# How a unit's value sums are turned back to queries: products with a weighted table in place of transposes

## The chip, the cores and the metric

The kernel runs on the 8 cores of one Trainium2 chip; no core needs another's data. The time is that of the slowest core, in device microseconds, over whole executions. PE is TensorE, DVE is VectorE, ACT is ScalarE, POOL is GpSimd, SP is SyncE's DMA queue.

## The reference

One transformer layer on x of shape (4, 1024, 128): x + attention(layernorm(x)), and then x + FFN(layernorm(x)).

```python
qkv = einsum('bsd,ndh->bnsh', layernorm(x), W_qkv)        # 16 heads of 8 features
attn = softmax(q k^T / sqrt(8) + causal mask)
out = einsum('bnqk,bnkh->bnqh', attn, v).reshape(B, 128, S)   # (n,q,h) read again as (d,s)
x = x + einsum('bds,nhd->bsd', out, W_out)                # a sum of W_out over (n,h), per d
x = x + sigmoid(xr W_r) * (square(relu(xk W_k)) W_v)      # xr, xk mix a row and the row before it
```

In the attention's last line each output element is an attention output (regrouped by the reshape) times `w_sum`, a per-feature sum of W_out. Two cores share one batch row: each has 512 queries (8 tiles of 64) and all 1024 keys.

## The kernel before, in words

Everything is one program per engine, ordered by hand with semaphores. The heads come in 8 pairs of 9 chunks, which gives `STEPS` = 72 steps. At step n PE does these in order:

- `second(n)`: scores, keys on partitions, of chunk n (bf16 products on tiles of 128 rows by 64 columns of the array, the two halves e = 0, 1 of a bank side by side).
- `first_pass(f)`: scores, queries on partitions, for a later pair. DVE reduces them to maxima (`reduce_chunk`, `whole_max`).
- `events(n)`: at 7 steps (4, 11, 20, 29, 38, 47, 56) `transpose_max(p)` turns pair p's 24 columns of maxima in `shared`, one PSUM bank; ACT copies them out (`copy_max`, behind the exponential of the step after) and a DMA sets them into `qa`, where `second` of pair p reads them.
- then `values(u, k)` at the 20 steps of `SET_STEPS`: probabilities times values into the bank `acc`, on tiles of 32 columns.

ACT takes the exponential of each `second` (`probs`), POOL masks it (`affine_select`), and `values` waits for both. POOL also splits the maxima into three bf16 parts (`split_max`).

Four heads are a unit. When its five sets are summed, `acc` holds, on 32 partitions a head, 8 values' sums and the sum of probabilities, with 512 queries along the free axis. `read_acc(u)` on ACT copies it to `oT`, every query tile twice, in two halves of 512 columns. PE turns each half with 4 transposes of 128x128 in f32 (`transpose_out`, L1032) into `shared`, at the steps of `OUT_STEPS` counted from the unit's first step: 31 and 35 for unit 0, 49 and 53 for unit 1, 61 and 68 for unit 2. For unit 3 the halves go to `shared` and `bank2[1]` after the last step. DVE inverts the sums (`invert_sums`) and, a step later, multiplies (`normalise_out`, two products of 64 partitions a half) into `att`. For units 0 to 2 POOL multiplies by `w_sum` and adds to `x1`; for unit 3 DVE does.

All users of `shared` take turns: `wait_shared` lets PE write only after the one before has been read, by ACT for maxima, by DVE for OUT. After the last turn PE runs 22 idle products (`keep_warm(WARM[1], bank2[0])`, two passes each) while DVE, POOL and ACT make the second layernorm, and goes on with the FFN.

Of the kernel before, what the change touches and what calls it, by code (L numbers as in the profile page):

```python
# [23 lines left out]
BF16 = mybir.dt.bfloat16  # L24
ALU = mybir.AluOpType
# [6 lines left out]
P = 64  # L32
# [69 lines left out]
OUT_STEPS = ((31, 35), (31, 35), (25, 32))  # L102
# [45 lines left out]
for _u in range(UNITS - 1):  # L148
    for _half, _lag in enumerate(OUT_STEPS[_u]):
        assert 2 * CHUNKS * _u + _lag not in EVENTS  # L150
        EVENTS[2 * CHUNKS * _u + _lag] = f"OUT{_u}{_half}"
# [6 lines left out]
USES = ["W", "MAX0"] + [EVENTS[s] for s in sorted(EVENTS)] + [f"OUT{UNITS - 1}0"]  # L158
# [3 lines left out]
def build(nc, x_keys, x_own, x_before, w_qkv, w_rest, mu, key_rows, query_rows, sel, before_rows, consts, out):  # L162
    ctx = ExitStack()
    with ctx:
# [31 lines left out]
        oT = sb("oT", [128, T, 2, P])  # L196
        inv = sb("inv", [128, 2, 4, GH])
# [4 lines left out]
        max_parts = sb("max_parts", [128, 2, PARTS * T], BF16)  # L202
# [16 lines left out]
        cst = sb("cst", [128, 2 * 128 + 3 + P])  # L219
# [79 lines left out]
        weighted = sem("weighted")  # L299
        att_ready = sem("att_ready")  # L300
        joined = sem("joined")
        last_out_full = sem("last_out_full")
# [12 lines left out]
        later_own_in = cst[:, 259:259 + P]  # L315
        has_before = cst[:, 258:259]
# [13 lines left out]
        def wait_shared(eng, name):  # L330

            before = USES[:USE[name]]
            outs = sum(other.startswith("OUT") for other in before)
            eng.wait_ge(shared_read, len(before) - outs)
            if outs:
                eng.wait_ge(att_ready, 2 * outs)
# [80 lines left out]
        def _(pool):  # L417
# [34 lines left out]
            g.memset(part_max[:, :, :], LOW).then_inc(filled, 1)  # L452
            pool.wait_ge(rest_in, 5 * 16)
# [9 lines left out]
            pool.wait_ge(filled, 6)  # L463
# [4 lines left out]
            def set_up_values_before():  # L468

                pool.wait_ge(filled, 6)  # L470
# [25 lines left out]
            for n in range(STEPS):  # L496

                places = [at for *_, at in second_pass(n)]
                cols = probs[:, n % PSLOTS, :].rearrange("p (a c) -> p a c", c=P)
                cols = cols[:, 0:places[1] // P + 1:places[1] // P, :] if len(places) > 1 else cols[:, 0:1, :]  # L500
                pool.wait_ge(exp_done, n + 1)
                g.affine_select(out=cols, in_=cols, compare_op=ALU.is_ge, fill=0.0, base=OWN,  # L502
                                pattern=[[0, len(places)], [1, P]], channel_multiplier=-1).then_inc(masked, 1)
                if n in SPLIT_AFTER:
                    split_max(SPLIT_AFTER[n])
                if n == 40:
                    g.tensor_scalar(one_less_mu[:, :], mus[:, :], -1.0, 1.0, ALU.mult, ALU.add).then_inc(pool_setup, 1)
                elif n in (41, 42):
                    pool.wait_ge(pool_setup, 3)
                    mix_weights(n - 41)  # L510
                name = EVENTS.get(n - 3, "")
                if name.startswith("OUT") and name[-1] == "1":

                    u = int(name[3])
                    if u == 0:
                        pool.wait_ge(own_in, 16)
                        pool.wait_ge(shared_read, reads("W"))
                    pool.wait_ge(att_ready, 4 * (u + 1))
# [3 lines left out]
                    pool.wait_ge(weighted, u + 1)  # L522
                    g.tensor_tensor(x1[:, :, cols], att[:, :, cols], x1[:, :, cols], ALU.add).then_inc(joined, 1)
# [6 lines left out]
        def _(act):  # L530
# [59 lines left out]
            def read_acc(u):  # L590
                act.wait_ge(sets_done, SETS * (u + 1))
                if u:
                    act.wait_ge(shared_full, USE[f"OUT{u - 1}1"] + 1)
# [42 lines left out]
        def _(dve):  # L636
# [92 lines left out]
            def invert_sums(u, half, bank):  # L729
                got = bank[:, :].rearrange("p (j n c) -> p j n c", j=4, n=GH)  # L730
                v.reciprocal(inv[:, half, :, :], got[:, :, :, H]).then_inc(inv_ready, 1)  # L731

            def normalise_out(u, half, bank):

                dve.wait_ge(inv_ready, 2 * u + half + 1)
                got = bank[:, :].rearrange("p (j n c) -> p j n c", j=4, n=GH)
                for e in range(2):
                    rows = slice(P * e, P * e + P)
                    dst = att[rows, :, :].rearrange("p h (n j) -> p j n h", j=T)[:, 4 * half:4 * half + 4,
                                                                                   GH * u:GH * u + GH, :]  # L740
                    v.tensor_tensor(dst, got[rows, :, :, 4 * e:4 * e + 4],
                                    inv[rows, half, :, :].unsqueeze(3).broadcast_to([P, 4, GH, 4]),
                                    ALU.mult).then_inc(att_ready, 1)
# [43 lines left out]
            for n in range(STEPS):  # L787
                for f in FP_AT[n]:
                    first_pass_read(f)
                name = EVENTS.get(n - 1, "")  # L790
                if name.startswith("OUT"):
                    normalise_out(int(name[3]), int(name[4]), shared)
                name = EVENTS.get(n, "")
                if name.startswith("OUT"):
                    dve.wait_ge(shared_full, USE[name] + 1)
                    invert_sums(int(name[3]), int(name[4]), shared)
# [14 lines left out]
            dve.wait_ge(shared_full, USE[f"OUT{u}0"] + 1)  # L811
            invert_sums(u, 0, shared)
            dve.wait_ge(last_out_full, 1)
            invert_sums(u, 1, bank2[1])
            normalise_out(u, 0, shared)
            normalise_out(u, 1, bank2[1])
            dve.wait_ge(att_ready, 4 * UNITS)
            v.tensor_tensor(att[:, :, cols], att[:, :, cols], w_sum[:, cols].unsqueeze(1).broadcast_to([128, 4, 32]),
                            ALU.mult).then_inc(weighted, 1)
            dve.wait_ge(weighted, UNITS)  # L820
# [34 lines left out]
        def _(pe):  # L855
# [48 lines left out]
            def first_pass(f):  # L904
# [20 lines left out]
                if ends:  # L925

                    if f < CHUNKS:
                        pe.wait_ge(filled, 4)
# [84 lines left out]
            def values(u, k):  # L1013
# [3 lines left out]
                if k == 0 and u:  # L1017
                    pe.wait_ge(acc_read, 2 * u)
                elif k == 0:
                    wait_before(pe, "out")  # L1020
# [37 lines left out]
            def events(n):  # L1058
# [4 lines left out]
                elif name:  # L1063
                    u, half = int(name[3]), int(name[4])
                    wait_shared(pe, name)
                    pe.wait_ge(acc_read, 2 * u + half + 1)
                    transpose_out(half, shared).then_inc(shared_full, 1)
# [15 lines left out]
            pe.wait_ge(acc_read, 2 * u + 1)  # L1083
            wait_shared(pe, f"OUT{u}0")
            transpose_out(0, shared).then_inc(shared_full, 1)
            pe.wait_ge(acc_read, 2 * u + 2)
            transpose_out(1, bank2[1]).then_inc(last_out_full, 1)
# [112 lines left out]
```

## Time and profile before

| | before |
|---|---|
| median of 3 runs | 116.36 us (116.33 to 116.66) |
| the profiled execution | 117.02 us, span 114.3 us on its slowest core |
| spans of the 8 cores | 113.7 to 114.3 us |
| busy: PE, DVE, ACT, POOL | 100.0, 78.0, 58.6, 49.6 us |
| granted TensorE clock | 0.994 to 0.997 of full speed |

The span is from the first to the last instruction of a core; 2.7 us of the profiled execution lie around it. The busy time of PE is a sum of pipelined matmuls. Times below are microseconds from the span's start.

### The profile page before, as it was taken

What the parts mean: (1) busy time and instruction counts of PE and PEld (TensorE: products, weight loads), DVE (VectorE), ACT (ScalarE), POOL (GpSimd) and SP (SyncE); (2) the same over time, 40 slices, a digit from 0 to 9 for tenths busy, and PEclk for the clock granted to TensorE, in tenths of its full rate; (3) what the DMA queues carried; (4) which work ended last, traced back from release to release, by engine and by line L of the source; (5) the groups of instructions that cost most, each with busy time, mean ns of one, the idle gap of its engine ahead of it and who ended that gap; (6) DMA issues with size and microseconds to landing.
All of it is one profiled execution on the core that took longest, in us unless ns stands there. A gap on an engine that the chain in (4) does not pass through costs nothing.

```text
span 114.3 us, 2840 instructions; the slowest of 8 cores (113.7 to 114.3 us)
## 1 busy us (share of the span) xinstructions
PE 100.0 (87%) x1071; PEld 60.6 (53%) x1071; DVE 78.0 (68%) x197; ACT 58.6 (51%) x115; POOL 49.6 (43%) x140
## 2 busy tenths in 40 slices
PE   4998996897688997999978999978999889798970
PEld 4996562273145753544643644644644534498850
DVE  5695597995799779887796699794941302384551
ACT  4013562523337556766686556694667985301530
POOL 6659289934002425235353355653356343505000
PEclk9999999999999999999999999999999999999997
DMA  2891334444343422000000000000000000000002
GB/s 87 183 270 56 61 76 148 128 142 140 62 106 94 116 58 91 7 1 0 8 3 1 1 6 0 2 0 8 0 0 6 5 0 0 6 0 0 0 0 92
DMA packets 4598, 5.61 MB, mean 49 GB/s; under 512 B 1154, under 2 KB 2930, under 8 KB 4586
## 3 DMA queue, kind: packets, MB, share of 16 engines
q1 hardware_dynamic: 4532, 5.44, 17.8%
q8 instruction: 8, 0.13, 0.5%
q14 instruction: 4, 0.03, 0.1%
q10 hardware_dynamic: 54, 0.01, 0.0%
HBM read 2.04 MB, written 0.26 MB: 20 GB/s over the span
## 4 chain that ended last, share of the span: by engine, by line
PE 52%; DVE 21%; ACT 11%; issue 7%; DMA 4%; POOL 3%; DVEq 0%; ACTq 0%; POOLq 0%
PE acc L1025 15%; PE scores L1054 12%; PE scores L923 8%; DVE part_max L711 7%; ACT probs L605 5%; DMA x<-x_keys 4%; PE shared L1032 3%; ACT oT L598 3%; DVE stats L641 2%; POOL rstd L430 2%; DVE rest L680 2%; PE acc L981 2%; PE scores L900 1%; DVE mean_var L647 1%; PE acc L974 1%
## 5 line engine op out<-in xcount | busy, mean ns | idle before, releaser
L711 DVE TENSOR_REDUCE part_max<-scores 128x1 f32<-128x512 f32 (+1 forms) x72 | 45.6, 683 | 8.6 <-PE scores L931 6.4
L605 ACT ACTIVATE probs<-scores 128x512 f32<-128x512 f32 x72 | 39.7, 606 | 21.9 <-PE scores L1054 21.6
L502 POOL TENSOR_SCALAR_AFFINE_SELECT probs<-probs 128x128 f32<-128x128 f32 (+1 forms) x72 | 20.2, 283 | 38.2 <-ACT probs L605 38.1
L923 PE MATMUL scores<-ka,qa 128*64 128x512 bf16 (+3 forms) x192 | 26.6, 329 | 3.6 <-DVE part_max L711 2.1
L1054 PE MATMUL scores<-qa,ka 128*64 128x512 bf16 (+7 forms) x256 | 27.5, 292 | 0.0
L1025 PE MATMUL acc<-probs,va 128*32 128x512 f32 (+7 forms) x256 | 19.4, 413 | 0.5 <-ACT probs L605 0.5
L1054 PEld LDWEIGHTS scores<-qa,ka 128*64 128x64 bf16 x256 | 10.5, 109 | 10.8 <-issue 4.2
L923 PEld LDWEIGHTS scores<-ka,qa 128*64 128x64 bf16 x192 | 9.6, 109 | 11.2 <-DVE part_max L711 6.1
L1025 PEld LDWEIGHTS acc<-probs,va 128*32 128x32 f32 x256 | 6.6, 108 | 8.6 <-issue 4.5
L860 PE MATMUL shared<-ident 128*128 128x128 f32 x44 | 7.8, 362 | 1.6 <-POOL ident L422 1.6
L931 PE MATMUL scores<-later_own,ident_b 128*64 128x128 bf16 (+1 forms) x80 | 8.6, 208 | 0.0
L860 PEld LDWEIGHTS shared<-ident 128*128 128x128 f32 x44 | 7.6, 275 | 1.6 <-POOL ident L422 1.6
L430 POOL TENSOR_TENSOR rstd<-var_eps,minus_half 128x4 f32<-128x4 f32 x3 | 3.1, 1017 | 7.1 <-DVE var_eps L650 7.1
L1032 PE MATMUL shared<-ident,oT 128*128 128x128 f32 x28 | 4.6, 285 | 1.8 <-ACT oT L598 1.1
L860 PE MATMUL scores<-ident 128*128 128x128 f32 x48 | 5.8, 277 | 0.0
L860 PEld LDWEIGHTS scores<-ident 128*128 128x128 f32 x48 | 5.5, 192 | 0.1
L439 POOL MEMSET ka<- 64x3072 f32 x2 | 5.3, 2653 | 0.1
L731 DVE RECIPROCAL inv<-shared 128x16 f32<-128x16 f32 x7 | 1.8, 256 | 5.1 <-PE shared L1032 5.1
L598 ACT ACTIVATE oT<-acc 128x512 f32<-128x512 f32 x8 | 4.4, 603 | 1.6 <-PE acc L1025 1.6
L1032 PEld LDWEIGHTS shared<-ident,oT 128*128 128x128 f32 x28 | 2.9, 140 | 3.8 <-issue 1.3
L931 PEld LDWEIGHTS scores<-later_own,ident_b 128*64 128x64 bf16 x80 | 4.6, 110 | 0.4
L548 ACT ACTIVATE xn<-x,shift,rstd 128x128 f32<-128x128 f32 x2 | 1.0, 494 | 6.7 <-DVE shift L654 6.7
(148 smaller groups left out, 116.7 us busy)
## 6 DMA issues: line engine op xcount, KB each, us to landing
ka<-k_parts SPq DMA_DIRECT2D x9, 128.0 KB
ka<-k_parts SPq DMA_DIRECT2D x9, 96.0 KB
qa<-q_parts SPq DMA_DIRECT2D x9, 64.0 KB
x<-x_keys SPq DMA_DIRECT2D x2, 256.0 KB, 4.4
qa<-q_parts SPq DMA_DIRECT2D x9, 48.0 KB
wr<-w_rest SPq DMA_DIRECT2D x1, 256.0 KB
x<-x_own SPq DMA_DIRECT2D x1, 256.0 KB, 4.7
out_x<-y SPq DMA_DIRECT2D x2, 128.0 KB, 1.8
```

Of the source, the lines that this page charges most:

```text
L430: g.tensor_tensor(rstd[:, cols], var_eps[:, cols], minus_half[:, cols], ALU.pow).then_inc(rstd_ready, 1)
L439: g.memset(rows[64:128, first:end, :].bitcast(F32), fill).then_inc(cleared_by_pool, 1)
L502: g.affine_select(out=cols, in_=cols, compare_op=ALU.is_ge, fill=0.0, base=OWN, pattern=[[0, len(places)], [1, P]], channel_multiplier=-1) ...
L598: s.activation(oT[:, js, :, :], src.unsqueeze(2).broadcast_to([128, 4, 2, P]), ACT.Copy).then_inc(acc_read, 1)
L605: s.activation(probs[:, n % PSLOTS, :], banks_of_second[BANK_OF[n]][:, :], ACT.Exp, scale=SCALE).then_inc(exp_done, 1)
L711: v.reduce_max(dst, src, AX.X).then_inc(s1_read, 1)
L860: mm(bank[:, 0:128], ident[:, :], ident[:, :], start=True, stop=True)
L923: last = mm(bank[P * e:P * e + P, at:at + n], qa[:, 2 * p + e, P * j:P * j + P], ka[:, 2 * p + e, k0:k0 + n], start=at == 0, stop=not ends)
L931: last = mm(places[P * e:P * e + P, :, :], ident_b[:, 0:P], later_own[:, :].unsqueeze(1).broadcast_to([128, len(ends), P]), start=False, s ...
L1025: last = mm(acc[VW * h:VW * h + VW, q0:q0 + count], va[:, GH * u + h, i, :], probs[:, n % PSLOTS, at:at + count], start=k == 0, stop=k == ...
L1032: last = nc.tensor.transpose(bank[:, 128 * j:128 * j + 128], oT[:, 4 * half + j, :, :].rearrange("p e q -> p (e q)"), ident[:, :])
L1054: last = mm(banks_of_second[BANK_OF[n]][P * e:P * e + P, at:at + count], ka[:, h, k0:k0 + P], qa[:, h, q0:q0 + count], start=True, stop=True)
```

## The change

`oT` holds every query tile once, copied by one ACT instruction for units 0 to 2 and by two halves for unit 3. The identity of the transposes gives way to a table `out_sel`: for unit u, half e and tile j it has, for each of 4 heads, 4 columns that pick a value's sum, already times `w_sum`, and one that picks the sum of probabilities: 20 columns. PE makes 16 f32 products a unit, two a tile, in tiles of 64 array columns, all into one bank. POOL makes the table at steps 10, 21, 44 and 50. DVE inverts and multiplies once a unit, POOL only adds. A unit's OUT is one event, at step 30, 48 and 62. The maxima are padded from 24 to 64 columns, so that their transpose is on a tile of 64 array columns.

```diff
-OUT_STEPS = ((31, 35), (31, 35), (25, 32))
+OUT_STEPS = (30, 30, 26)
+WEIGH_AT = 10, 21, 44, 50
...
+            g.memset(max_parts[:, :, PARTS * T:P], 0.0).then_inc(filled, 1)
...
+            def weigh_columns(u, e):
+                sel = out_sel[:, u, e, :, :, :]
+                weights = w_sum[:, 32 * u:32 * u + 32].rearrange("p (n j) -> p j n", j=T)
+                g.tensor_tensor(sel[:, :, :, 0:4], out_columns[:, e, :, 0:4].unsqueeze(1).broadcast_to([128, T, GH, 4]),
+                                weights.unsqueeze(3).broadcast_to([128, T, GH, 4]), ALU.mult).then_inc(out_sel_ready, 1)
+                g.tensor_copy(sel[:, :, :, 4], out_columns[:, e, :, 4].unsqueeze(1).broadcast_to([128, T, GH])
+                              ).then_inc(out_sel_ready, 1)
...
-                    g.tensor_tensor(att[:, :, cols], att[:, :, cols],
-                                    w_sum[:, cols].unsqueeze(1).broadcast_to([128, 4, 32]), ALU.mult).then_inc(weighted, 1)
...
-                for half in range(2):
-                    js = slice(4 * half, 4 * half + 4)
-                    src = acc[:, :].rearrange("p (j q) -> p j q", q=P)[:, js, :]
-                    s.activation(oT[:, js, :, :], src.unsqueeze(2).broadcast_to([128, 4, 2, P]),
-                                 ACT.Copy).then_inc(acc_read, 1)
+                src = acc[:, :].rearrange("p (j q) -> p j q", q=P)
+                if u < UNITS - 1:
+                    s.activation(oT[:, :, :], src, ACT.Copy).then_inc(acc_read, 1)
+                else:
+                    for js in (slice(0, 4), slice(4, T)):
+                        s.activation(oT[:, js, :], src[:, js, :], ACT.Copy).then_inc(acc_read, 1)
...
+            def normalise_out(u):
+                dve.wait_ge(inv_ready, u + 1)
+                dst = att[:, :, :].rearrange("p h (n j) -> p j n h", j=T)[:, :, GH * u:GH * u + GH, :]
+                v.tensor_tensor(dst, out_of_unit()[:, :, :, 0:4], inv[:, :, :].unsqueeze(3).broadcast_to([128, T, GH, 4]),
+                                ALU.mult).then_inc(att_ready, 1)
...
-                nc.tensor.transpose(shared[0:PARTS * T, 0:64].bitcast(BF16), max_parts[:, p % 2, :],
+                nc.tensor.transpose(shared[0:P, 0:64].bitcast(BF16), max_parts[:, p % 2, :],
...
-            def transpose_out(half, bank):
-                for j in range(4):
-                    last = nc.tensor.transpose(bank[:, 128 * j:128 * j + 128],
-                                               oT[:, 4 * half + j, :, :].rearrange("p e q -> p (e q)"), ident[:, :])
+            def turn_out(u, js):
+                for j in js:
+                    for e in range(2):
+                        at = GH * OUT_COLS * j
+                        last = mm(shared[P * e:P * e + P, at:at + GH * OUT_COLS], oT[:, j, :],
+                                  out_sel[:, u, e, j, :, :].rearrange("p n c -> p (n c)"), start=True, stop=True)
```

The constants grow by 40 f32 columns (the picking columns), loaded with the others.

## Rows read from the trace of the kernel before

**Rows 1.** Shares of the chain by engine, part 4 of the page.

```profile
PE 52%; DVE 21%; ACT 11%; issue 7%; DMA 4%; POOL 3%; DVEq 0%; ACTq 0%; POOLq 0%
```

**Rows 2.** Timeline of PE, step 20: start us, us, engine, line, work.

```profile
52.55 0.39 PE L923 MATMUL scores<-ka,qa 128*64 128x512 bf16 x2
52.87 0.23 PE L939 MATMUL shared<-ident_b,max_parts 128*24 128x128 bf16 x1
53.02 0.41 PE L1054 MATMUL scores<-qa,ka 128*64 128x448 bf16 x4
```

**Rows 3.** Timeline, around OUT at steps 35 and 68.

```profile
65.80 0.38 PE L923 MATMUL scores<-ka,qa 128*64 128x512 bf16 x2
...
66.69 0.41 PE L1054 MATMUL scores<-qa,ka 128*64 128x512 bf16 x2
...
93.20 0.41 PE L1054 MATMUL scores<-qa,ka 128*64 128x384 bf16 x4
...
94.12 0.41 PE L1054 MATMUL scores<-qa,ka 128*64 128x320 bf16 x4
```

**Rows 4.** Timeline, steps 26 to 31.

```profile
57.25 0.41 PE L1054 MATMUL scores<-qa,ka 128*64 128x256 bf16 x4
...
57.70 1.08 ACT L605 ACTIVATE probs<-scores 128x512 f32<-128x512 f32 x2 [0.58 <-PE scores L1054]
...
59.62 1.61 ACT L605 ACTIVATE probs<-scores 128x512 f32<-128x512 f32 x3
...
59.76 0.22 PE L939 MATMUL shared<-ident_b,max_parts 128*24 128x128 bf16 x1 [0.59 <-POOL max_parts L492]
...
59.91 0.41 PE L1054 MATMUL scores<-qa,ka 128*64 128x448 bf16 x4
...
61.06 0.27 ACT L535 ACTIVATE max_rows<-shared 24x128 bf16<-24x128 bf16 x1
...
61.37 0.66 PE L1032 MATMUL shared<-ident,oT 128*128 128x128 f32 x4 [0.34 <-ACT max_rows L535]
...
61.96 1.07 PE L1025 MATMUL acc<-probs,va 128*32 128x512 f32 x8
```

**Rows 5.** Waits of PE for POOL: us in total, times, longest.

```profile
PE shared L939 <- POOL max_parts L492: 1.4, 3, 0.6
```

**Rows 6.** Line 1114: its weight loads in two stretches of 5 ns; its matmuls.

```profile
108.73 0.14 PEld L1114 LDWEIGHTS scores<-wr,x_mix 128*64 128x64 f32 x2 [0.33 <-issue]
...
108.73 0.20 PEld L1114 LDWEIGHTS scores<-wr,x_mix 128*64 128x64 f32 x4 [0.33 <-issue]
...
108.73 1.09 PE L1114 MATMUL scores<-wr,x_mix 128*64 128x128 f32 x16
```

**Rows 7.** Groups of instructions by line and form.

```profile
L520 POOL TENSOR_TENSOR att<-att,w_sum 128x128 f32<-128x128 f32 x3 | 1.4, 458 | 0.0
...
L630 ACT ACTIVATE k_relu<-scores 128x256 f32<-128x256 f32 x2 | 0.8, 384 | 1.1 <-PE scores L1107 0.6 <-PE scores L1109 0.5
...
L454 POOL CAST later_own<-cst 128x64 bf16<-128x64 f32 x1 | 0.2, 242 | 0.0
```

**Rows 8.** Timeline, steps 59 to 67.

```profile
88.26 1.08 ACT L598 ACTIVATE oT<-acc 128x512 f32<-128x512 f32 x2
...
89.95 0.11 PEld L1054 LDWEIGHTS scores<-qa,ka 128*64 128x64 bf16 x2 [0.26 <-DMA qa<-max_rows]
...
92.20 1.07 PE L1025 MATMUL acc<-probs,va 128*32 128x512 f32 x8 [0.53 <-ACT probs L605]
```

**Rows 9.** Timeline, the tail.

```profile
98.58 1.09 ACT L598 ACTIVATE oT<-acc 128x512 f32<-128x512 f32 x2 [1.58 <-PE acc L1025]
...
100.21 5.08 PE L860 MATMUL scores<-ident 128*128 128x128 f32 x44
...
102.40 0.47 DVE L641 BATCH_NORM_STATS2 stats<-x 128x6 f32<-128x32 f32 x4
...
105.59 0.46 PE L1095 MATMUL scores<-ident,x1n 64*128 64x64 f32 x8 [0.31 <-DVE x1n L660]
```

More of the change, by code:

```diff
@@ L101 @@
 ACC_STEPS = (27, 27, 23)
-OUT_STEPS = ((31, 35), (31, 35), (25, 32))
+OUT_STEPS = (30, 30, 26)
+OUT_COLS = 5
+WEIGH_AT = 10, 21, 44, 50
 SET_AT = {}
@@ L148 @@
 for _u in range(UNITS - 1):
-    for _half, _lag in enumerate(OUT_STEPS[_u]):
-        assert 2 * CHUNKS * _u + _lag not in EVENTS
-        EVENTS[2 * CHUNKS * _u + _lag] = f"OUT{_u}{_half}"
+    assert 2 * CHUNKS * _u + OUT_STEPS[_u] not in EVENTS
+    EVENTS[2 * CHUNKS * _u + OUT_STEPS[_u]] = f"OUT{_u}"
 LATE = STEP_OF[STEPS - 1] + 3
@@ L157 @@
 BEFORE_USES = ["scores 0", "scores 1"] + list(BEFORE.values())
-USES = ["W", "MAX0"] + [EVENTS[s] for s in sorted(EVENTS)] + [f"OUT{UNITS - 1}0"]
+USES = ["W", "MAX0"] + [EVENTS[s] for s in sorted(EVENTS)] + [f"OUT{UNITS - 1}"]
 USE = {name: n for n, name in enumerate(USES)}
@@ L195, in build @@
         y = sb("y", [128, 4, D])
-        oT = sb("oT", [128, T, 2, P])
-        inv = sb("inv", [128, 2, 4, GH])
+        oT = sb("oT", [128, T, P])
+        inv = sb("inv", [128, T, GH])
         part_max = sb("part_max", [128, 2, T * PW])
@@ L201, in build @@
         max_rest = sb("max_rest", [128, T])
-        max_parts = sb("max_parts", [128, 2, PARTS * T], BF16)
+        max_parts = sb("max_parts", [128, 2, P], BF16)
         max_rows = sb("max_rows", [PARTS * T, 2, 128], BF16)
@@ L218, in build @@
         masks_before = sb("masks_before", [T, 128 + S], BF16)
-        cst = sb("cst", [128, 2 * 128 + 3 + P])
+        cst = sb("cst", [128, 2 * 128 + 3 + P + 2 * GH * OUT_COLS])
+        out_sel = sb("out_sel", [128, UNITS, 2, T, GH, OUT_COLS])
         ident = sb("ident", [128, 128])
@@ L298, in build @@
         inv_ready = sem("inv_ready")
-        weighted = sem("weighted")
+        out_sel_ready = sem("out_sel_ready")
         att_ready = sem("att_ready")
         joined = sem("joined")
-        last_out_full = sem("last_out_full")
         tail_full = sem("tail_full")
@@ L315, in build @@
         later_own_in = cst[:, 259:259 + P]
+        out_columns = cst[:, 259 + P:].rearrange("p (e n c) -> p e n c", e=2, n=GH)
         has_before = cst[:, 258:259]
@@ L335, in wait_shared @@
             if outs:
-                eng.wait_ge(att_ready, 2 * outs)
+                eng.wait_ge(att_ready, outs)
         def reads(name):
@@ L462, in _ @@
             g.memset(va[:, :, :, H + 1:VW], 0.0).then_inc(filled, 1)
-            pool.wait_ge(filled, 6)
+            pool.wait_ge(filled, 7)
             clear(ka, 1, ONES_PAIR)
@@ L468, in set_up_values_before @@
             def set_up_values_before():
-                pool.wait_ge(filled, 6)
+                pool.wait_ge(filled, 7)
                 pool.wait_ge(v_ready, 2)
@@ L510, in _ @@
                     mix_weights(n - 41)
+                elif n in WEIGH_AT:
+                    if n == WEIGH_AT[0]:
+                        pool.wait_ge(shared_read, reads("W"))
+                    for e in range(2):
+                        weigh_columns(WEIGH_AT.index(n), e)
                 name = EVENTS.get(n - 3, "")
-                if name.startswith("OUT") and name[-1] == "1":
+                if name.startswith("OUT"):
                     u = int(name[3])
@@ L516, in _ @@
                         pool.wait_ge(own_in, 16)
-                        pool.wait_ge(shared_read, reads("W"))
-                    pool.wait_ge(att_ready, 4 * (u + 1))
+                    pool.wait_ge(att_ready, u + 1)
                     cols = slice(32 * u, 32 * u + 32)
-                    g.tensor_tensor(att[:, :, cols], att[:, :, cols],
-                                    w_sum[:, cols].unsqueeze(1).broadcast_to([128, 4, 32]), ALU.mult).then_inc(weighted, 1)
-                    pool.wait_ge(weighted, u + 1)
                     g.tensor_tensor(x1[:, :, cols], att[:, :, cols], x1[:, :, cols], ALU.add).then_inc(joined, 1)
@@ L592, in read_acc @@
                 if u:
-                    act.wait_ge(shared_full, USE[f"OUT{u - 1}1"] + 1)
-                for half in range(2):
-                    js = slice(4 * half, 4 * half + 4)
-                    src = acc[:, :].rearrange("p (j q) -> p j q", q=P)[:, js, :]
-                    s.activation(oT[:, js, :, :], src.unsqueeze(2).broadcast_to([128, 4, 2, P]),
-                                 ACT.Copy).then_inc(acc_read, 1)
+                    act.wait_ge(shared_full, USE[f"OUT{u - 1}"] + 1)
+                src = acc[:, :].rearrange("p (j q) -> p j q", q=P)
[4 more added lines that the diff above has]
+                        s.activation(oT[:, js, :], src[:, js, :], ACT.Copy).then_inc(acc_read, 1)
             for n in range(STEPS):
@@ L727, in first_pass_read, with out_of_unit, invert_sums @@
                     whole_max(f // CHUNKS)
[L729 to L743, printed above, removed]
+            def out_of_unit():
+                return shared[:, 0:T * GH * OUT_COLS].rearrange("p (j n c) -> p j n c", n=GH, c=OUT_COLS)
+            def invert_sums(u):
+                dve.wait_ge(shared_full, USE[f"OUT{u}"] + 1)
+                v.reciprocal(inv[:, :, :], out_of_unit()[:, :, :, 4]).then_inc(inv_ready, 1)
+            def normalise_out(u):
[3 more added lines that the diff above has]
+                                ALU.mult).then_inc(att_ready, 1)
             def column(k):
@@ L791, in _ @@
                 if name.startswith("OUT"):
-                    normalise_out(int(name[3]), int(name[4]), shared)
+                    normalise_out(int(name[3]))
                 name = EVENTS.get(n, "")
                 if name.startswith("OUT"):
-                    dve.wait_ge(shared_full, USE[name] + 1)
-                    invert_sums(int(name[3]), int(name[4]), shared)
+                    invert_sums(int(name[3]))
                 name = BEFORE.get(n - 1, "")
@@ L810, in _ @@
             stats_of(x1, range(4), slice(0, 32 * u), 0)
[L811 to L820, printed above, removed]
+            invert_sums(u)
+            normalise_out(u)
+            dve.wait_ge(att_ready, UNITS)
             v.tensor_tensor(x1[:, :, cols], att[:, :, cols], x1[:, :, cols], ALU.add).then_inc(tail_dve, 1)
@@ L927, in first_pass @@
                     if f < CHUNKS:
-                        pe.wait_ge(filled, 4)
+                        pe.wait_ge(filled, 5)
                     places = bank[:, :].rearrange("p (a c) -> p a c", c=P)[:, ends[0] // P::7 - ends[0] // P or 1, :]
@@ L1017, in values @@
                 if k == 0 and u:
-                    pe.wait_ge(acc_read, 2 * u)
+                    pe.wait_ge(acc_read, u)
                 elif k == 0:
@@ L1027, in values @@
                 last.then_inc(sets_done, 1)
-            def transpose_out(half, bank):
-                for j in range(4):
-                    last = nc.tensor.transpose(bank[:, 128 * j:128 * j + 128],
-                                               oT[:, 4 * half + j, :, :].rearrange("p e q -> p (e q)"), ident[:, :])
+            def turn_out(u, js):
+                for j in js:
+                    for e in range(2):
+                        at = GH * OUT_COLS * j
+                        last = mm(shared[P * e:P * e + P, at:at + GH * OUT_COLS], oT[:, j, :],
+                                  out_sel[:, u, e, j, :, :].rearrange("p n c -> p (n c)"), start=True, stop=True)
                 return last
@@ L1063, in events @@
                 elif name:
-                    u, half = int(name[3]), int(name[4])
+                    u = int(name[3])
                     wait_shared(pe, name)
-                    pe.wait_ge(acc_read, 2 * u + half + 1)
-                    transpose_out(half, shared).then_inc(shared_full, 1)
+                    pe.wait_ge(out_sel_ready, 4 * (u + 1))
+                    pe.wait_ge(acc_read, u + 1)
+                    turn_out(u, range(T)).then_inc(shared_full, 1)
                 if n in BEFORE:
@@ L1082, in _ @@
             u = UNITS - 1
[L1083 to L1087, printed above, removed]
+            wait_shared(pe, f"OUT{u}")
+            pe.wait_ge(out_sel_ready, 4 * UNITS)
+            pe.wait_ge(acc_read, u + 1)
+            turn_out(u, range(0, 4))
+            pe.wait_ge(acc_read, u + 2)
+            turn_out(u, range(4, T)).then_inc(shared_full, 1)
             keep_warm(WARM[1], bank2[0])
@@ L1156 @@
     before_rows = np.zeros((T, 128 + S), bf16)
-    consts = np.zeros((128, 2 * 128 + 3 + P), np.float32)
+    consts = np.zeros((128, 2 * 128 + 3 + P + 2 * GH * OUT_COLS), np.float32)
     for n in range(N):
@@ L1165 @@
     for q in range(P):
-        consts[[q, P + q], 259 + q + 1:] = LOW
+        consts[[q, P + q], 259 + q + 1:259 + P] = LOW
+    for n in range(GH):
+        for e in range(2):
+            at = 259 + P + OUT_COLS * (GH * e + n)
+            for c in range(4):
+                consts[VW * n + 4 * e + c, at + c] = 1
+            consts[VW * n + H, at + 4] = 1
     consts[0:VW:2, 256] = 1
```

## The prediction

> **What bounds the kernel now.** I read the page's chain first: PE holds 52% of it, DVE 21%, ACT 11% [rows 1]. Then I read the timeline at each place the change touches, to see which wait ends last there. From step 13 on, PE sets the pace where `values` sits between the steps; DVE's reductions keep up. There, what PE saves is gained one for one. At the ends of units 0 and 1 (steps 26 to 31) there are no `values`, and the order is ruled by POOL's split of the maxima and ACT's copies. At the start of unit 3 it is ruled by the last maxima's DMA. The tail is a serial chain over all engines.
>
> **How PE passes from one tile form to another.** At step 20 a first pass of 512 columns starts at 52.55 and would be through at 52.77 (512 columns at 2.4 GHz are 0.21 us). The transpose of the maxima, on a 24-column tile, starts at 52.87; its 128 columns take 0.05, and the next scores start at 53.02 [rows 2]. So 0.10 us goes ahead of it and 0.10 behind it. The OUT half at step 35 shows the same: would-be start 66.02, next scores 66.69, so 0.67 us for 4 transposes. At step 68 it is 93.41 to 94.12, 0.71 us [rows 3]. Scores are on 64-column tiles, maxima and `values` on 32, transposes on 128. I read the gap as the array running empty between forms.
>
> **1. Padded maxima.** On a 64-column tile the transpose has the form of its neighbours, so it costs 0.05 in place of 0.25. PE waits for POOL ahead of three of the seven [rows 5]; there only the gap behind is gained, 0.10. MAX7 at step 56 stands directly before `values`, so a switch remains: 0. Sum: 3 x 0.20 + 3 x 0.10 = 0.9 us. Bounds: 0, if the gap belongs to transposes as such, to 1.4.
>
> **2. What one turn costs.** A unit has 16 products of f32, two passes each: 32 weight loads of 64 columns and 32 streams of 20. The nearest row is line 1114, the same form with 128 columns. Its first two loads stand in 0.14 us together, and with the next two it is 0.20 [rows 6]: the two halves e load side by side, and a pair follows 0.06 after the one before. The pair's full pitch there is (1.09 - 0.28)/15 x 2 = 0.11, set by the 128 streamed columns [rows 6]. With 20 columns the load is the longer part, so I take 0.06 a pair: 16 pairs are 0.96 us. Bounds: 0.85 to 1.8 (pitch 0.11). Before, a unit's two halves cost 1.2 to 1.4. The Trainium skill, "TensorE: Matmul & The Clock Gate", Part 3, says that a weight load overlaps running matmuls only if its row groups differ; here all loads use all rows, and by that rule alone a turn would take, as an estimate from the page's load (64/1.2 ns) and issue floor (25 ns), 32 x 0.078 = 2.5 us. The trace speaks against it: the second pair of loads runs while the first pair's matmuls do [rows 6].
>
> **3. Units 0 and 1 (OUT at 30 and 48).** Times of unit 0 [rows 4]. The chain up to MAX4 at 59.76 doesn't change: scores 57.25, exponential 57.70, POOL's mask and split. second(30) then starts at 59.82, not 59.91, and its exponential can start 0.45 later, 60.27. ACT has one copy less, so exponentials 28 and 29 start 0.49 earlier, at 59.13 and 59.62, and 30 is limited by PE: 60.27. The maxima's copy follows at 60.75 (61.06 before), and PE may write `shared` 0.31 after that, 61.06. So ACT's saved half microsecond gives only 0.3, since OUT now stands one step closer behind the copy that it waits for. The turn ends at 62.02. second(31) and its first pass, 1,088 columns, which ran before OUT until now, take some 0.5, and a switch of 0.1 brings `values` to 62.6, against 61.96. It is 0.65 later. The second half at step 35, 0.67, is gone. Net: 0. Unit 1 has the same pattern: 0. Queued behind DVE's wait for the turn is the reduction of the next first pass, which PE has not made yet, so nothing is late there.
>
> **4. POOL.** It gets 4 instructions a unit: two products of 128x128, 0.46 each, and two copies of 32 columns, near 0.24 [rows 7]: 1.4 us at steps 10, 21, 44 and 50, less 0.46 at each join. Queued behind are the masks of the next steps; `values` needs them three steps later. After step 50 the masks 51 to 53, the join of unit 1 (moved to step 51) and MAX7's split follow. I reckon the split done some 0.2 us before PE asks for it at step 56. So 0, and up to 1.0 if POOL takes twice that.
>
> **5. Unit 2 and the start of unit 3.** ACT's copy starts at 88.26, and one of two goes: exponentials 60 to 67 could start 0.49 earlier. second(63) waits for the DMA of the last maxima, at 89.95 [rows 8]. The turn runs from 88.9 to 89.86 and just fits before that. So the exponential that `values` waits for at 92.20 (step 64) is limited by PE behind the DMA, and I give it 0.2 earlier. The half at step 68 goes with its two switches, 0.7. Sum 0.9 us; bounds 0.5 to 1.2.
>
> **6. Tail.** Before, `acc` is copied from 98.58 and the second statistics start at 102.40 [rows 9]. After: a copy of 256 columns, 0.38 [rows 7], lets PE start at 99.0; the turn ends at 99.96; then one reciprocal, one product and one addition on DVE in place of seven instructions. The statistics start near 101.2, 1.2 us earlier, and x1n would be ready at 104.4. But PE's 44 idle passes stand between: they start at 100.06, 0.15 earlier than now, and at 0.112 a pass with a switch of 0.1 they end near 105.1, while x1n's transposes start at 105.59 now. So of 1.2 us only 0.5 is gained; the rest hides behind the warm-up. Bounds 0.3 to 0.6.
>
> **7. Start.** One memset more on POOL and 20 KB more of constants. POOL waits for DVE just behind it, and nothing waits for the constants in the chain. 0; 0.2 if that cover is gone.
>
> **Sum**: 0.9 + 0 + 0 + 0.9 + 0.5 = 2.3 us off. The profiled execution took 117.02 (span 114.3); it would take 114.7 (span 112.0). The median of the runs, 116.36, lies 0.66 under that execution, so I forecast 114.1.
>
> **Rivals.**
> - *The loads of a pair go one after the other.* A turn costs 32 x 0.06 = 1.9 us, 0.94 more. Units 0 and 1 lose 0.94 each, unit 2 0.85 (its turn ends at 90.8, behind the DMA), and the tail 0.94, since the warm-up starts that much later: +3.7, in all +1.4, 117.8 us. It decides the sign from a turn of about 1.5 us. For it: the rule of section 2 and 32 passes where there were 8. Against it: [rows 6]. 0.10.
> - *The gap isn't the tile form's.* The padding gives nothing: 2.3 - 0.9 = 1.4 off, 115.0. Against it: the gap is the same 0.1 at a 24-column and a 128-column tile. 0.10.
> - *POOL becomes late.* Tables on operands with many short runs may take it twice as long; masks and MAX7 follow, and the maxima's DMA with them: +0.9, 115.0. 0.10.
> - *ACT's place and PE's stalls eat most of it*: OUT at 30 and 48 costs 0.5 more a unit and the DMA keeps unit 3 where it is, +1.2: 115.3. 0.08.
> - *The forecast*, 114.1, its own range 113.4 to 114.9. 0.62.
>
> **How the numbers follow.** No change can be told from a measurement within 0.3% (0.35 us). Faster: the forecast, the two at 115.0 and most of the one at 115.3 make 0.86. Slower: 0.10. Same: 0.04. The range leaves out the slow rival and little else: 113.2 to 115.8.
>
> **What would show it.** MAX transposes cost PE 0.06 at steps 4, 20 and 38, without gaps. A turn is 32 matmuls in 0.9 to 1.0 us; 1.9 would be the first rival. OUT at step 30 starts 0.3 us behind the maxima's copy on ACT, which itself comes 0.3 earlier. `values` follows second(67) with no OUT between it and the end. In the tail, DVE's x1n is ready some 0.7 us before PE's idle passes end, and PE, not DVE, releases the transposes of x1n. The forecast is wrong if a turn is over 1.3 us, if the masks come later than PE at steps 49 to 56, or if the gaps around the maxima remain.

## The result, and the profile after

The changed kernel takes 114.46 us (median of 4 runs, 114.06 to 114.80) against 116.51 us before; the ratio is 0.9832, 95% interval 0.9806 to 0.9857. That is 2.0 us less; 114.1 was forecast. On the chips of the experiments the clock of a whole die was at times lowered: ratios leave such executions out, and traces are compared on cores at full clock.

The page of the changed kernel, busy times and shares of the chain, to be read beside [rows 1]:

```profile
PE 97.9 (87%) x1167; PEld 61.6 (55%) x1167; DVE 74.1 (66%) x180; ACT 56.9 (51%) x112; POOL 52.5 (47%) x154
...
PE 66%; DVE 15%; ACT 8%; issue 6%; POOL 2%; DVEq 0%; ACTq 0%; POOLq 0%
```

PE's share of the chain grew from 52% to 66%. By line, 5% are the idle products of the tail (`PE scores L863`), which now stand in the chain in place of DVE's second layernorm. Another 7% (`PE shared L863`) are idle products at the start, where the chain before went through the load of x and DVE's statistics; the kernel with the padding alone (e2) has these 7% too, so they say nothing of the products.

**A ruler.** The spans differ in how soon x lands: the first product of `place_first_max` is at 27.38 before and at 26.78 after, and it differs as much among the cores of one kernel (26.77 to 27.38 before). From that product on, cores of a kernel at full clock agree within 0.1 us. So I give each event as its distance from that product, worked out from the timelines (us, one core at full clock each; MAX3 to MAX7 are the starts of those transposes on PE, "copy" is the last start of the copy of `acc`, "x1n" is how far the transposes of x1n start behind that copy, "y" is DVE's first instruction that writes the output tile y):

| kernel | MAX3 | MAX4 | MAX6 | MAX7 | copy | x1n | y |
|---|---|---|---|---|---|---|---|
| before | 25.49 | 32.38 | 48.75 | 57.79 | 71.20 | 7.01 | 83.83 |
| changed | 25.14 | 31.90 | 47.94 | 56.84 | 69.55 | 6.68 | 81.86 |
| e1_unpadded | 25.49 | 32.38 | 48.75 | 57.81 | 70.53 | 6.68 | 82.84 |
| e2_only_padded | 25.14 | 31.91 | 48.05 | 57.00 | 70.54 | 7.02 | 83.18 |
| e3_out_step_later | 25.14 | 31.91 | 47.46 | 55.90 | 68.57 | 6.68 | 80.88 |
| e4_warm_18 | 25.14 | 31.90 | 47.94 | 56.84 | 69.51 | 6.03 | 81.16 |
| e5_half_by_half | 25.15 | 31.91 | 48.66 | 58.29 | 71.64 | 6.96 | 84.23 |
| e6_tables_twice | 25.14 | 31.90 | 47.93 | 57.76 | 70.43 | 6.68 | 82.74 |
| e7_all | 25.15 | 31.91 | 47.46 | 55.92 | 68.56 | 6.02 | 80.20 |
| e9_out_later_warm_18 | 25.15 | 31.91 | 47.47 | 55.90 | 68.64 | 6.03 | 80.29 |
| e8_out_two_later | 25.15 | 31.91 | 47.13 | 55.66 | 68.33 | 6.02 | 79.97 |

From before to changed y comes 1.97 us earlier, which is the measured gain.

**Step 20** of the changed kernel, timeline of PE, beside [rows 2]:

```profile
51.70 0.39 PE L926 MATMUL scores<-ka,qa 128*64 128x512 bf16 x2
51.92 0.22 PE L942 MATMUL shared<-ident_b,max_parts 128*64 128x128 bf16 x1
51.92 0.40 PE L1059 MATMUL scores<-qa,ka 128*64 128x448 bf16 x3
```

The transpose of the maxima starts when the 512 columns ahead of it are through, and the next scores start beside it. The 0.25 us that the transpose cost here have become next to nothing.

**Steps 26 to 31**, timeline, beside [rows 4]:

```profile
56.17 0.41 PE L1059 MATMUL scores<-qa,ka 128*64 128x256 bf16 x4
...
57.59 0.61 ACT L609 ACTIVATE oT<-acc 128x512 f32<-128x512 f32 x1
...
58.07 1.69 ACT L618 ACTIVATE probs<-scores 128x512 f32<-128x512 f32 x3
...
58.68 0.22 PE L942 MATMUL shared<-ident_b,max_parts 128*64 128x128 bf16 x1 [0.59 <-POOL max_parts L504]
...
59.66 0.25 ACT L548 ACTIVATE max_rows<-shared 24x128 bf16<-24x128 bf16 x1
...
59.96 1.11 PE L1037 MATMUL shared<-out_sel,oT 128*64 128x20 f32 x32 [0.60 <-ACT max_rows L548]
...
60.91 0.39 PE L1059 MATMUL scores<-qa,ka 128*64 128x384 bf16 x4
...
61.48 1.06 PE L1028 MATMUL acc<-probs,va 128*32 128x512 f32 x8
```

From the scores of step 26 (56.17), MAX4 is 2.51 behind as before, the turn starts 3.79 behind (4.12 before), and `values` 5.31 (4.71). A turn holds PE 0.95 us, from 59.96 to the next scores at 60.91. PE waits 0.60 for ACT's copy of the maxima, with a step of scores left that it does only afterwards.

**MAX7 and the start of unit 3**, timeline, beside [rows 8]:

```profile
82.22 0.29 POOL L514 TENSOR_SCALAR_AFFINE_SELECT probs<-probs 128x128 f32<-128x128 f32 x1 [0.20 <-ACT probs L618]
...
83.28 0.20 POOL L504 TENSOR_TENSOR max_parts<-max_rest,max_parts 128x8 bf16<-128x8 f32 x1
...
83.31 0.41 PE L1059 MATMUL scores<-qa,ka 128*64 128x448 bf16 x4
...
83.62 0.22 PE L942 MATMUL shared<-ident_b,max_parts 128*64 128x128 bf16 x1
...
83.80 1.07 PE L1028 MATMUL acc<-probs,va 128*32 128x320 f32 x16
...
87.62 1.12 PE L1037 MATMUL shared<-out_sel,oT 128*64 128x20 f32 x32 [0.18 <-ACT oT L609]
...
88.56 0.41 PE L1059 MATMUL scores<-qa,ka 128*64 128x512 bf16 x2
...
90.66 1.06 PE L1028 MATMUL acc<-probs,va 128*32 128x512 f32 x8 [0.39 <-ACT probs L618]
```

The same place in the kernel before:

```profile
84.10 0.20 POOL L492 TENSOR_TENSOR max_parts<-max_rest,max_parts 128x8 bf16<-128x8 f32 x1
...
84.83 0.41 PE L1054 MATMUL scores<-qa,ka 128*64 128x448 bf16 x4
...
85.17 0.23 PE L939 MATMUL shared<-ident_b,max_parts 128*24 128x128 bf16 x1
...
85.18 1.08 PE L1025 MATMUL acc<-probs,va 128*32 128x320 f32 x16
```

And in the kernel with the padding alone (e2):

```profile
83.32 0.41 PE L1055 MATMUL scores<-qa,ka 128*64 128x448 bf16 x4
83.56 0.22 PE L940 MATMUL shared<-ident_b,max_parts 128*64 128x128 bf16 x1
83.72 1.07 PE L1026 MATMUL acc<-probs,va 128*32 128x320 f32 x16
```

From the scores of step 56 to `values` it is 0.35 us before, 0.40 in e2 and 0.49 now. Two things lie in this. First, the padded MAX7 no longer has the form of `values`: in e2 they follow it by 0.16, where before both started within 0.01. Second, POOL's split comes late: before, it ended 0.87 ahead of MAX7, and now it ends at 83.48, 0.14 ahead, the same distance as at MAX4, where PE waits for it. MAX7 stands 0.31 behind its scores and not 0.24 as in e2, and `values` follow it by 0.18 (0.15 on another core at full clock). The masks are not what holds `values`: by the kernel's text those of step 56 need the mask of chunk 52, and that one is over before the mask at 82.22 (chunk 53) starts. The tables are not what holds the split either. The mask at 82.22, ahead of it, had itself waited 0.20 for ACT's exponential; the scores of step 56 now start 1.09 behind that mask and not 1.79 (83.04 to 84.83), since the OUT half at step 53 between them is gone.

**The tail**, timeline, beside [rows 9]:

```profile
96.33 0.66 ACT L612 ACTIVATE oT<-acc 128x256 f32<-128x256 f32 x2 [1.58 <-PE acc L1028]
...
96.86 1.12 PE L1037 MATMUL shared<-out_sel,oT 128*64 128x20 f32 x32 [0.59 <-ACT oT L612]
...
97.90 5.18 PE L863 MATMUL scores<-ident 128*128 128x128 f32 x44
...
99.16 0.47 DVE L654 BATCH_NORM_STATS2 stats<-x 128x6 f32<-128x32 f32 x4
...
101.62 0.66 DVE L673 TENSOR_SCALAR x1n<-x,rstd,shift 128x128 f32<-128x128 f32 x2
...
103.01 0.46 PE L1102 MATMUL scores<-ident,x1n 64*128 64x64 f32 x8
```

The second statistics start 2.83 us behind the copy (3.82 before): DVE's path is 1.0 shorter. x1n is ready at 102.28, yet PE takes it at 103.01, with no wait in brackets: PE had been in its own idle products until then.

### The profile page after: what moved, and what is told of

Same layout as the page of the kernel before. It is cut to its first block, busy times and chain, and to the rows that moved or that the text cites. A ratio compares the mean times of both kernels' runs of the same rounds, so it can differ in the third digit from the quotient of the medians.

```text
span 111.9 us, 3026 instructions; the slowest of 8 cores (111.5 to 111.9 us)
## 1 busy us (share of the span) xinstructions
PE 97.9 (87%) x1167; PEld 61.6 (55%) x1167; DVE 74.1 (66%) x180; ACT 56.9 (51%) x112; POOL 52.5 (47%) x154
## 4 chain that ended last, share of the span: by engine, by line
PE 66%; DVE 15%; ACT 8%; issue 6%; POOL 2%; DVEq 0%; ACTq 0%; POOLq 0%
PE acc L1028 16%; PE scores L1059 13%; PE scores L926 9%; PE shared L863 7%; DVE part_max L724 7%; PE scores L863 5%; PE shared L1037 4%; ACT probs L618 3%; DVE rest L693 2%; PE acc L984 2%; PE scores L903 1%; ACT oT L609 1%; PE scores L934 1%; PE acc L977 1%; DVE k_parts L695 1%
## 5 line engine op out<-in xcount | busy, mean ns | idle before, releaser
L1059 PEld LDWEIGHTS scores<-qa,ka 128*64 128x64 bf16 x256 | 11.1, 109 | 9.3 <-ACT probs L618 5.6
L863 PE MATMUL shared<-ident 128*128 128x128 f32 x44 | 7.6, 356 | 1.6 <-POOL ident L424 1.6
L863 PEld LDWEIGHTS shared<-ident 128*128 128x128 f32 x44 | 7.4, 269 | 1.6 <-POOL ident L424 1.6
L1037 PE MATMUL shared<-out_sel,oT 128*64 128x20 f32 x128 | 4.5, 213 | 2.0 <-ACT max_rows L548 1.2
L1037 PEld LDWEIGHTS shared<-out_sel,oT 128*64 128x64 f32 x128 | 4.1, 138 | 3.2 <-ACT max_rows L548 1.8
L863 PE MATMUL scores<-ident 128*128 128x128 f32 x48 | 5.9, 279 | 0.0
L863 PEld LDWEIGHTS scores<-ident 128*128 128x128 f32 x48 | 5.5, 192 | 0.1
L747 DVE RECIPROCAL inv<-shared 128x32 f32<-128x32 f32 x4 | 1.4, 358 | 5.2 <-PE shared L1037 5.2
```

Source lines behind the costliest of these rows:

```text
L863: mm(bank[:, 0:128], ident[:, :], ident[:, :], start=True, stop=True)
L1037: last = mm(shared[P * e:P * e + P, at:at + GH * OUT_COLS], oT[:, j, :], out_sel[:, u, e, j, :, :].rearrange("p n c -> p (n c)"), start=Tr ...
L1059: last = mm(banks_of_second[BANK_OF[n]][P * e:P * e + P, at:at + count], ka[:, h, k0:k0 + P], qa[:, h, q0:q0 + count], start=True, stop=True)
```

## The experiments

**Padding taken back** (e1) **and padding alone** (e2).

```diff
 e1, from the changed kernel
-nc.tensor.transpose(shared[0:P, 0:64].bitcast(BF16), max_parts[:, p % 2, :],
+nc.tensor.transpose(shared[0:PARTS * T, 0:64].bitcast(BF16), max_parts[:, p % 2, 0:PARTS * T],
 e2, from the kernel before
+            g.memset(max_parts[:, :, PARTS * T:P], 0.0).then_inc(filled, 1)
...
-nc.tensor.transpose(shared[0:PARTS * T, 0:64].bitcast(BF16), max_parts[:, p % 2, :],
+nc.tensor.transpose(shared[0:P, 0:64].bitcast(BF16), max_parts[:, p % 2, :],
...
```

> The changed kernel, with the maxima's transpose on 24 columns again. Theory (0.1 us of gap at each change of tile form): the seven transposes cost PE 0.25 again where PE is not waiting for POOL; in the traces the padding took about 0.7 us off up to MAX6 and gave 0.14 back at MAX7, so this should be 0.6 us slower than the changed kernel, 115.1 us, with gaps of 0.10 on both sides at steps 4, 20 and 38. Rival (the padding is idle and the gain came from elsewhere): 114.5 us.

> The kernel before, with the padded maxima alone. Theory: 0.6 to 0.9 us faster than before, 115.6 to 115.9 us, and the two parts (padding and products) add up to the whole gain. Rival: equal to before, 116.5 us.

Measured by the ruler: without padding y is 0.98 us later than in the changed kernel; with padding alone it is 0.65 earlier than before (time ratio 0.996, interval 0.9905 to 1.0016, so the time alone would not show it). Step 20 of e1, timeline of PE:

```profile
51.61 0.39 PE L926 MATMUL scores<-ka,qa 128*64 128x512 bf16 x2
51.93 0.23 PE L942 MATMUL shared<-ident_b,max_parts 128*24 128x128 bf16 x1
52.08 0.41 PE L1059 MATMUL scores<-qa,ka 128*64 128x448 bf16 x4
```

Both gaps of 0.10 are back with the 24 columns and nothing else changed: they belong to the change of form. The rival is refuted. The two parts don't simply add up, as I had expected: the padding is worth 0.65 alone and 0.98 beside the products. Alone, the gap behind MAX4 is swallowed, because ACT, with two copies to make, holds PE afterwards anyway: the OUT half starts 1.62 behind MAX4 in e2 and 1.61 before, while the turn starts 1.28 behind it in the changed kernel and 1.39 in e1. And MAX7 on 64 columns gives back 0.13 between it and the copy. Beside the products it gives nothing back: `values` follow MAX7 by 0.18 on 64 columns and by 0.19 on 24 (e1, 84.25 to 84.44). Why they come so late there, with no change of form between them, stays open; the split is as late in e1. e1's own time (116.6 to 116.9 us, ratio to before 1.0016, 0.9976 to 1.0055) missed the expected 115.1 and is no measure of the gap: on 5 of its 8 cores the clock fell in the profiled execution, see the last section.

**OUT one step later** (e3).

```diff
-OUT_STEPS = (30, 30, 26)
+OUT_STEPS = (31, 31, 26)
```

> The changed kernel with OUT of units 0 and 1 one step later (31 and 49), as the first half had it before. Theory (PE stands idle 0.6 us at step 30 and 48 for ACT's copy of the maxima and then does a step of scores that it could have done meanwhile): values of the next unit start 0.5 us earlier in each of two units, 0.9 to 1.0 us less, 113.5 us. Rival (the step's exponential or DVE's reduction then becomes late and takes the place of the wait): under 0.3 us of gain, 114.2 to 114.5 us.

y is 0.98 us earlier than in the changed kernel, as expected (time ratio to before 0.9877, 0.9768 to 0.9985). The timelines of ACT and PE at steps 30 and 31:

```profile
60.08 0.25 ACT L548 ACTIVATE max_rows<-shared 24x128 bf16<-24x128 bf16 x1
```

```profile
59.60 0.41 PE L1059 MATMUL scores<-qa,ka 128*64 128x384 bf16 x4
...
60.38 1.11 PE L1037 MATMUL shared<-out_sel,oT 128*64 128x20 f32 x32
61.42 1.07 PE L1028 MATMUL acc<-probs,va 128*32 128x512 f32 x8
```

Step 31's scores now run while ACT copies, and `values` follows the turn directly. MAX4 to MAX6 is 15.56 us in place of 16.04. The rival is refuted: all of it reaches y, so nothing else became late.

**Fewer idle products** (e4).

```diff
-WARM = 22, 22, 2
+WARM = 22, 18, 2
```

> The changed kernel with 18 idle products in the tail in place of 22 (8 passes fewer, 0.114 us each: 0.91 us). Theory (x1n is ready 0.73 us before the idle passes end): PE's transposes of x1n then wait for DVE and the tail is 0.7 us shorter, 113.8 us, at the same granted clock. Rival (the clock falls during the gap, and the FFN's products take longer): no gain or a loss, 114.5 us or more.

The transposes of x1n follow the copy after 6.03 us, not 6.68, and from there y is 5.62 behind as in all others: the FFN's products did not slow down (time ratio to before 0.9778, 0.9706 to 0.9851). Timeline of the tail:

```profile
98.15 4.29 PE L863 MATMUL scores<-ident 128*128 128x128 f32 x36
...
102.60 0.46 PE L1102 MATMUL scores<-ident,x1n 64*128 64x64 f32 x8 [0.17 <-DVE x1n L673]
```

Now the wait for DVE is in the row.

**One half of the array after the other** (e5).

```diff
-                for j in js:
-                    for e in range(2):
+                for e in range(2):
+                    for j in js:
```

> The changed kernel, with the products of a turn in another order: first all of half e = 0, then all of e = 1, so that neighbours are on the same 64 columns of the array. Theory (the turn's pace is that of the weight loads, 0.053 us for 64 f32 columns, which go side by side only when neighbours are on different columns): 32 loads one after the other, a turn of 1.8 to 1.9 us in place of 0.94, four times, 3.4 to 3.8 us slower than the changed kernel, 118 us. Rival (the pace is that of issuing, some 0.029 us a pass whatever the columns): a turn stays at 0.94 us and the time at 114.5.

On cores at full clock y is 2.37 us later than in the changed kernel, and 0.40 later than before. The time, 117.9 us and 1.0154 of before (1.0125 to 1.0184), agrees with the expected 118 by luck: 3.4 to 3.8 us were expected from the turns, and the rest is three cores whose clock fell (0.985 each, 115.6 to 116.0 us against 113.8 to 114.4 on the others). Its first turn, timeline of PE:

```profile
60.00 1.66 PE L1037 MATMUL shared<-out_sel,oT 128*64 128x20 f32 x29 [0.59 <-ACT max_rows L548]
61.45 0.35 PE L1059 MATMUL scores<-qa,ka 128*64 128x384 bf16 x1
61.50 0.33 PE L1037 MATMUL shared<-out_sel,oT 128*64 128x20 f32 x3
```

From the first to the last of the 29 starts it is 1.66 - 0.21 = 1.45 us (0.21 is the last one's own time): 0.052 a pass on the same columns, against 0.95/32 = 0.030 when neighbours are on different columns. The number of instructions is the same, so issuing is ruled out as the limit: passes on different columns go side by side, and those on the same columns do not. The size was under the expectation: the last passes overlap with the scores that follow, so that by the ruler units 0 and 1 lose 0.71 and 0.73 and unit 2 0.64; and in the tail, where the order changes halves every four tiles, 32 loads took 1.32 us in place of 1.04, so it lost 0.28. What I had expected to hurt four times by 0.9 did so three times by some 0.7.

**POOL's tables made twice** (e6; the first copy goes to a tensor that nobody reads).

```diff
...
-                    for e in range(2):
-                        weigh_columns(WEIGH_AT.index(n), e)
+                    for copy in (spare_sel, out_sel):
+                        for e in range(2):
+                            weigh_columns(WEIGH_AT.index(n), e, copy)
...
```

> The changed kernel, with POOL making each table twice (the first copy into a spare tensor): 8 instructions in place of 4 at steps 10, 21, 44 and 50, 1.2 to 1.4 us more of POOL each. Theory (POOL's split for MAX7 comes less than 0.1 us before or after PE asks for it): MAX7 and all behind it are 1.1 to 1.3 us later, 115.7 us, while MAX1 to MAX6 stay where they are. Rival (POOL has cover everywhere): 114.5 us.

MAX1 to MAX6 stay within 0.01 us; MAX7 is 0.92 later and y 0.88, under the expected 1.1 to 1.3 (ratio to before 0.9924, 0.9849 to 1.0000). Timeline at MAX7:

```profile
84.20 0.20 POOL L505 TENSOR_TENSOR max_parts<-max_rest,max_parts 128x8 bf16<-128x8 f32 x1
...
84.54 0.22 PE L944 MATMUL shared<-ident_b,max_parts 128*64 128x128 bf16 x1 [0.83 <-POOL max_parts L505]
```

POOL is covered at three of four places, and at the fourth the margin was nearly used up: of some 1.2 us more work there, 0.9 came through. The 0.20 that POOL waited for ACT ahead of the split is most of the margin.

**The versions that beat both** (e7, e9, e8).

```diff
 e7, from the changed kernel: e3 and e4, and
-WEIGH_AT = 10, 21, 44, 50
+WEIGH_AT = 10, 21, 33, 39
...
+                cols = PARTS * T if p == PAIRS - 1 else P
...
 e9: e3 and e4 alone.   e8: e4, and
-OUT_STEPS = (30, 30, 26)
+OUT_STEPS = (32, 32, 26)
```

> The changed kernel with OUT at steps 31 and 49, 18 idle products in the tail, MAX7 alone on 24 columns (its neighbour behind is values, on 32), and the tables of units 2 and 3 at steps 33 and 39. Theory: 1.0 from OUT's place, 0.7 from the tail, 0.1 to 0.2 from MAX7: 1.8 us less than the changed kernel, 112.7 us. Rival (gains stand in each other's way, for example MAX7's DMA then holds second(63)): 113.3 us or more.

> The changed kernel with OUT of units 0 and 1 at steps 31 and 49 and 18 idle products in the tail, nothing else. Theory (the two gains add up; the different place of the tables and the width of MAX7 were worth nothing): 1.0 + 0.7 = 1.7 us less than the changed kernel, 112.8 us. Rival (one of the two other parts carried some of it): 113.0 us or more, and values, OUT and the last copy elsewhere in the trace.

> As the kernel with OUT at 31 and 49 and 18 idle products, but OUT at 32 and 50, one step later still, behind the first values of the next unit. Theory (PE still stands idle some 0.2 us for ACT's copy at 31): 0.2 us less in each of two units, 112.4 us. Rival (by then ACT is waiting for PE's scores and a turn between them only moves the wait): equal, 112.8 us.

> The kernel with OUT at steps 32 and 50 and 18 idle products once more, for its time: the first look had no time that can be set beside the others. By the trace it is 0.3 us shorter than with OUT at 31 and 49 (112.7 us): 112.4 us.

e7's y is 1.66 us earlier than the changed kernel's (1.8 expected), e9's 1.57 (1.7 expected): OUT's place and the tail add up, and tables and MAX7's width together are worth 0.1 at most. In e7 the split still ends 0.17 ahead of MAX7 with the tables at 33 and 39: their place was not what made it late. Four of e9's executions took 112.63 to 113.59 us. With OUT at 32 and 50 (e8) y is 0.32 earlier still (0.4 expected), so its rival, an equal time, is refuted by the ruler; e10, the same kernel again, has y at 79.97 too, and its median is 112.54 us, the lowest 112.30, against 116.81 before on the same chip; ratio 0.9636, interval 0.9600 to 0.9673. That is the fastest version, 3.6% under the kernel before where the change alone gives 1.7%.

## Why the prediction was right, step by step

- **1, padded maxima: 0.9 forecast, 0.98 measured** beside the products. The gap is the tile form's, as said; e1 shows it. The sentence on MAX7 (a switch remains: 0) holds: in e2, where nothing is late, `values` lose 0.05 there. At step 4 only the gap behind was gained, 0.13 and not 0.20.
- **2, one turn: 0.96 forecast, 0.95 measured.** The choice of the weight loads as the limit, and of pairs that load side by side, is what carried the forecast; e5 shows both. That it is the load and not the stream of 20 columns is argued: at the pitch of [rows 6] such a stream would take 0.02, as an estimate. The Trainium skill, "TensorEngine Tiling (Array Packing)", Key Properties, says that different tiles can load weights and multiply in parallel, which this case's trace bears out: 0.059 us a pair on different columns against 0.104 for two in a row on the same. The rule of the Trainium skill, "TensorE: Matmul & The Clock Gate", Part 3, that was weighed against it, of loads that overlap only across row groups, does not hold here: all loads use all rows, and a turn took 0.95 us and not the 2.5 of the estimate made by it; even e5's passes on the same columns took 0.052 and not 0.078.
- **3, units 0 and 1: 0 forecast, 0.00 measured**: without the padding (e1) MAX6 is at 48.75 as before, and MAX7 at 57.81 against 57.79. The turn came 0.33 earlier (0.31 forecast) and `values` 0.60 later (0.65), and the half that fell away paid for it. I took this as an outcome; it was in fact the largest gain left lying there, as e3 shows.
- **4, POOL: 0 forecast, 0.1 to 0.2 lost.** From the scores of step 56 to `values` the changed kernel takes 0.09 more than e2, and e1 (83.91 to 84.44) 0.18 more than the kernel before. The split ends 0.14 ahead of MAX7 (0.2 forecast), but MAX4 shows that 0.14 pass from the split's end to PE's start, so MAX7 itself comes 0.07 late. This step missed by that size. Its reason, the tables' time on POOL, was not the one at work: the split stands behind ACT's exponential 53, and PE comes sooner. The sign named in the forecast, masks later than PE at steps 49 to 56, did not appear. The step's upper bound of 1.0 was near what e6 gives (0.9) for twice the work.
- **5, unit 2: 0.9 forecast, 0.86 measured.** From the scores of step 57 (86.19 before, 84.81 after) to `values` of unit 3 (92.20 and 90.66) it is 5.85 us in place of 6.01, 0.16 less (0.2 forecast), and from there to the copy of `acc` (98.58 and 96.33) 5.67 in place of 6.38: the half at step 68 gave 0.7, as forecast. second(63) follows the turn without a wait: the turn just took the place of the DMA.
- **6, tail: 0.5 forecast, 0.33 measured.** The mechanism was right, down to x1n being ready 0.73 before the idle products end (0.7 forecast). Two sizes were off: PE's turn starts 0.53 behind ACT's, not 0.42, and an idle pass takes (5.18 - 0.28)/43 = 0.114, not 0.112. The statistics start 2.83 behind the copy and not 2.6 as forecast; that cost nothing behind the idle products.
- **Sum: 2.3 forecast, 1.97 measured.** The shortfall of 0.33 is some 0.18 of step 4 (by e1, the order in which the padding is worth 0.98) and 0.17 of step 6, less 0.08 that step 1 gave more; step 5 and rounding are the rest. The number came out near for the reasons given, but for step 4. That two executions took 114.06 and 114.12 us, just as forecast, is luck: the ruler's gain is 1.97 and not 2.3.
- **The rivals**: serial loads are what e5 makes of the kernel, slower than before as that rival had it, though by 0.4 us by the ruler and not 1.4, since a serial turn costs some 0.7 more and not 0.94, and 0.28 in the tail. The gap that isn't the form's is refuted by e1. POOL's lateness exists at a fifth of the size given or less. ACT's place does not eat the gain: OUT at 30 and 48 cost 0.00 in sum and `values` of unit 3 came earlier; but the stall that this rival feared is there, and e3 takes 0.98 out of it.

## What to carry to other kernels

Where small products of different tile shapes alternate on TensorE, count the changes of form before counting columns: here each cost 0.10 us, and filling 40 unused columns with zeros paid 0.98 us, half of the gain. The products with 20 streamed columns follow at 0.030 us a pass with neighbours on different columns of the array and at 0.052 on the same, so the order of the loops counts. When a wait gets shorter, look again at the order around it: an OUT placed one or two steps later, and idle products sized for the old tail, were together worth 1.57 to 1.89 us, nearly as much again as the change. And where a part is taken out ahead of a transpose, look at what else must be ready for it: here another engine's split, 0.87 us early before, was just late.

## What the runs showed of the hardware

In e1's profiled execution, five of eight cores had a mean clock of 0.978 to 0.985. On one of them, stretches around the turn of unit 0 (columns: stretch; its length, then each engine's busy time; the granted clock is the number ahead of the last two):

```profile
58.00:60.00 2.00, 1.41 (x19) 0.71 (x15) 2.00 (x4) 1.96 (x4) 1.45 (x7) 1.00 0.00 0
60.00:62.00 2.00, 1.41 (x42) 1.10 (x38) 0.86 (x2) 0.74 (x2) 0.59 (x2) 1.00 0.00 0
62.00:64.00 2.00, 2.00 (x16) 0.39 (x12) 1.36 (x3) 0.60 (x1) 0.29 (x1) 0.52 0.02 3
64.00:66.00 2.00, 2.00 (x26) 1.20 (x24) 0.32 (x1) 0.70 (x2) 0.16 (x1) 0.63 0.00 0
```

PE was busy 2.82 of 4 us, with the waits for POOL and ACT and a turn of 20-column streams in it, and then the clock fell to 1.2 GHz. `values` of unit 1 took 1.94 us in place of 1.06, and y came 84.35 us behind the ruler's start in place of 82.84: 1.5 us, three quarters of what the change is worth. Core 6 of the same execution was busy the same 2.82 us of these 4 and stayed at 2.4 GHz, and so did core 5 of the changed kernel, busy 2.82 as well; e5's core 0 fell there too (0.86 in 60 to 62 us, then 0.50). So PE's busy time in this stretch does not tell which core falls, and what does stays open.

How often it happened can be counted from the clocks on record. Of the cores with a mean clock above 0.95, over all executions, it was under 0.99 on 40 of 74 in e1 and 15 of 28 in e5; on 8 of 86 in e2, 2 of 32 in the changed kernel, 4 of 38 in e3 and 2 of 44 in e4; on 1 of 44 in e9 and on none of 78 in e8 and e10 together; and on 30 of 398 in the kernel before, run beside the experiments. The time is that of the slowest core, so one such core is enough: two of the four executions of the changed kernel had one (0.985 and 0.978, spans of 112.7 us against 111.9) and took 114.79 and 114.80 us, the others 114.06 and 114.12. Every execution of e1 had some. That is why taking the padding back costs 0.98 us by the ruler and some 2.3 in time, though on another chip. The counts come from different chips, and those of e8 to e10 can't be told from the changed kernel's.
